# Six buffers of scaled banks instead of four, and a later load of the tower weights

### Which function is being tuned?

```python
# e: [1024, 32 fields, 32 dims], gathered from 32 tables by ids
def _cin_forward(inputs, filters):
    x0 = prev = inputs
    outs = []
    for W in filters:                      # W[0]: [32*32, 128], then [32*128, 128]
        z = jnp.einsum('bhd,bmd->bhmd', x0, prev)
        b, h, m, d = z.shape
        z = z.reshape(b, h * m, d)
        cur = jax.nn.relu(jnp.einsum('bpd,pn->bnd', z, W[0]))
        prev = cur
        outs.append(cur)
    return jnp.sum(jnp.concatenate(outs, axis=1), axis=-1)

z = _cin_forward(e, (filter_0, filter_1))  # [1024, 256]
h = jnp.concatenate([z, dense_ctx], axis=1)
h = jnp.maximum(h @ W_top1 + b_top1, 0.0)
h = jnp.maximum(h @ W_top2 + b_top2, 0.0)
y = h @ W_top3
```

### What does the change do?

The rotation has six buffers, five of their own and a sixth in the place of the raw layer-0 filters `w0_raw`, which are used only at the start. The load of the tower weights waits also for `c0_ready` to count all nine runs of layer 0 (`len(RUNS)`), that is, until ScalarE has written layer 0 of the last chunk.

```diff
-SUMS = 4
+SUMS, SUMS_OWN = 6, 5
...
+        spare_sums = w0_raw[:, 0:(SUMS - SUMS_OWN) * 2 * HPB].rearrange("p (s k x) n -> p s k x n", k=2, x=HPB)
+
+        def sums_of(at):
+
+            x = at % SUMS
+            return scaled_t[:, x] if x < SUMS_OWN else spare_sums[:, x - SUMS_OWN]
...
-        scaled_t = sb("scaled_t", [P, SUMS, 2, HPB, N])
+        scaled_t = sb("scaled_t", [P, SUMS_OWN, 2, HPB, N])
...
             def load_tower():
                 sp.wait_ge(f1_lo, GROUPS1 - len(F1_POOL))
                 sp.wait_ge(f1_lo_pool, len(F1_POOL))
+                sp.wait_ge(c0_ready, len(RUNS))
                 sp.dma_start(wt1_sb, wt1.rearrange("(t p) n -> p t n", p=P)).then_inc(tower_in, 16)
...
-                more = scaled_t[:, at % SUMS, 0:len(banks), first:]
+                more = sums_of(at)[:, 0:len(banks), first:]
...
-                    dst = scaled_t[:, at % SUMS, place]
+                    dst = sums_of(at)[:, place]
```

### What does the profiler show before the change?

The page is one execution under the profiler, slowest core; times in us unless marked ns, Lnnn a source line. Parts: engine busy times, 40 slices in busy tenths (PEclk is TensorE's granted clock), DMA queues, the critical chain, the costliest instruction groups (busy, mean ns, idle before and its releaser), DMA issues. The chain is left out here.

```text
span 259.9 us, 3843 instructions; the slowest of 8 cores (255.4 to 259.9 us)
## 1 busy us (share of the span) xinstructions
PE 242.4 (93%) x1021; PEld 184.6 (71%) x1021; DVE 211.8 (81%) x595; ACT 200.2 (77%) x679; POOL 153.6 (59%) x119
## 2 busy tenths in 40 slices
PE   7698978999994999999989999999969999979997
PEld 6476766888773768886868688768846688748585
DVE  1578999889990999879975999599956999559991
ACT  4367979899746986999489978998559978869711
POOL 5735656545865269845868378825535374979630
PEclk9979999999996799999999999999999999999999
DMA  5337876964982793858583975589963428210000
GB/s 122 102 90 208 199 143 104 276 164 71 252 198 45 159 237 73 169 102 226 116 170 69 224 166 123 105 205 235 225 141 68 71 40 163 52 32 0 0 3 0
DMA packets 19417, 33.45 MB, mean 129 GB/s; under 512 B 2242, under 2 KB 8900, under 8 KB 19396
## 3 DMA queue, kind: packets, MB, share of 16 engines
q0 software_dynamic: 7856, 15.21, 34.0%
q1 hardware_dynamic: 11396, 17.41, 23.0%
q10 hardware_dynamic: 144, 0.59, 0.8%
HBM read 17.61 MB, written 0.92 MB: 71 GB/s over the span
## 5 line engine op out<-in xcount | busy, mean ns | idle before, releaser
L646 DVE SCALAR_TENSOR_TENSOR acc_dve<-ring,ecol,acc_dve 128x128 f32<-128x128 f32 x448 | 122.1, 341 | 26.0 <-PE ring L840 16.1
L484 ACT ACTIVATE scaled_t<-ring,ecol 128x128 f32<-128x128 f32 x384 | 110.0, 407 | 32.8 <-DMA acc_pool<-scaled_t 19.7
L838 PE MATMUL ring<-f1l,c0h 128*128 128x512 f32 x256 | 105.0, 410 | 9.2 <-ACT scaled_t L484 5.7
L840 PE MATMUL ring<-f1h,c0l 128*128 128x512 f32 x256 | 101.8, 398 | 0.0
L839 PE MATMUL ring<-f1h,c0h 128*128 128x512 f32 x256 | 101.8, 398 | 0.0
L838 PEld LDWEIGHTS ring<-f1l,c0h 128*128 128x128 f32 x256 | 48.9, 191 | 31.9 <-ACT scaled_t L484 9.6
L361 POOL TENSOR_TENSOR acc_pool<-acc_pool,scaled_t 128x1024 f32<-128x1024 f32 (+2 forms) x28 | 50.1, 1790 | 22.0 <-DMA acc_pool<-scaled_t 18.3
L359 POOL DMA_DIRECT2D acc_pool<-scaled_t x35 | 36.3, 1045 | 43.8 <-ACT scaled_t L484 39.6
L840 PEld LDWEIGHTS ring<-f1h,c0l 128*128 128x128 f32 x256 | 48.8, 190 | 11.4
L839 PEld LDWEIGHTS ring<-f1h,c0h 128*128 128x128 f32 x256 | 49.0, 191 | 9.8
L484 ACT ACTIVATE acc_pool<-ring,ecol 128x128 f32<-128x128 f32 x128 | 41.5, 405 | 0.0
(11 more groups left out here) (112 smaller groups left out, 177.0 us busy)
## 6 DMA issues: line engine op xcount, KB each, us to landing
acc_pool<-scaled_t POOLq DMA_DIRECT2D x21, 512.0 KB
eshift<-scratch SPq DMA_DIRECT2D x28, 256.0 KB, 5.1
e<-scratch SPq DMA_DIRECT2D x21, 256.0 KB, 5.0
acc_pool<-scaled_t POOLq DMA_DIRECT2D x14, 256.0 KB
w_raw<-in_w SPq DMA_DIRECT2D x8, 256.0 KB, 8.1
scratch<-emb SPq DMA_DIRECT2D x14, 64.0 KB
w_raw<-in_wt SPq DMA_DIRECT2D x1, 768.0 KB
w_raw<-in_w ACTq DMA_DIRECT2D x1, 576.0 KB
```

Of the source, the lines that this page charges most:

```text
L484: one = nc.scalar.activation(into, ring[:, bank, x * N:(x + 1) * N], ACT.Copy, scale=ecol[:, c, k * F + h + x:k * F + h + x + 1])
L646: nc.vector.scalar_tensor_tensor(out=acc, in0=t, scalar=e, in1=acc, op0=ALU.mult, op1=ALU.add).then_inc(mac_done, 1)
L838: pe.matmul(o, ch, f1l[:, h:h + HPB], start=True, stop=False)
L840: pe.matmul(o, cl, f1h[:, h:h + HPB], start=False, stop=True).then_inc(filled, 1)
```

### What were the times without the change?

| | us |
|---|---|
| time before, median of 3 runs (lowest, highest) | 263.74 (263.11, 264.91) |
| the profiled execution's own time | 262.04 |
| span of its slowest core (core 4) | 259.9 |
| spans of the other cores | 255.4 to 259.6 |
| busy: TensorE matmuls | 242.4 (93%) |
| busy: VectorE | 211.8 (81%) |
| busy: ScalarE | 200.2 (77%) |
| busy: GpSimd | 153.6 (59%) |
| DMA queue of the additions and gathers, share of 16 engines | 34.0% |

### Faster or slower?

The kernel now needs 2.9% less time.

| | before | after |
|---|---|---|
| time, median (lowest, highest) | 263.43 us (262.30, 264.91) | 255.51 us (254.27, 256.59) |
| ratio after / before, 95% interval | | 0.971 [0.967, 0.975] |
| the profiled execution's own time | 262.04 us | 255.07 us |
| span of its slowest core (core 4 both times) | 259.9 us | 253.1 us |
| busy VectorE on that core | 211.8 us | 218.8 us |

The kernel is 2.9% faster, 7.9 us by the medians. In some executions of any of these kernels the cores of one die run at a lower granted clock and end some per cent later; these are left out of all ratios here.

The account below looks back on a forecast made before the run. TensorE paces steady chunks at 27.0 us; elsewhere ScalarE's buffer waits on DMA additions hold it. Excesses of 4.2, 1.5 and 3.1 make 8.8 us, less about 2: 7 of 263.7 go, giving 256.7 us, 253.5 to 261.8 (8 in 10).

Parts of the forecast that it names:

- a quiet chunk of 27.0 us: Steady chunk from 155.37 to 182.41 us, taken as TensorE's own pace where nothing else holds it: 27.0 us.
- The first chunk's 4.2 us: Interval between chunk closings from 68.57 to 99.80 us: 4.2 us too long against 27.0, expected to go.
- The two chunks after it: The two intervals up to 155.37 us: together 1.5 us too long against 27.0 each, expected to go.
- The fifth chunk's 3.1 us: Interval from 182.41 to 212.59 us, with the tower load beside stalled additions: 3.1 us too long, expected to go.
- About 2 us are to be taken off for waits that stay: Off the 8.8 us sum: other cores stall less; GpSimd's waits for DMA additions and the last DMA addition (4.52 us) remain.
- The strongest case for the other side: Load moved to 219 us stretches last DMA addition from 4.5 to about 9 us, chunks stay held; near 264 us.

Follow-up runs that it names:

- the control: The full change unaltered, run on the same chip as the kernel with products three banks later in chunk 2: 254.95 us, ratio 0.9739 to the kernel before.

### Why the prediction came out near, and where its terms were off

The measured time, 255.51 us, is 1.2 us under the predicted 256.7 and well inside 253.5 to 261.8. The main cause is the one forecast: ScalarE no longer waits for a buffer of scaled banks that a DMA addition still reads. That wait was 19.7 us on the slowest core and is 1.2 us now, and with the six buffers alone, the load left where it was, the kernel ran at 0.978 [0.9755, 0.9804] of the time before. The later load of the tower weights is a second cause: alone it gave 0.991 [0.9887, 0.9937]. Both together gave 0.971 [0.967, 0.975].

The prediction's sum was made of excesses over a quiet chunk of 27.0 us, a chunk's length being the distance between the GpSimd additions that close the sums of successive chunks. Point by point, on the slowest core:

- *The first chunk's 4.2 us would go.* Only 2.4 us went (31.2 to 28.8). This is the term that was mis-sized most. The prediction followed ScalarE and TensorE and took VectorE for granted. With the stall gone, VectorE reaches its next two products (of shifted embeddings, for a later chunk's layer 0) 5 us earlier, while GpSimd is still adding, and they take 4.40 us instead of 1.28. With all additions of that chunk moved to DMA they took 1.28 us again on every core. That GpSimd's additions lengthen the products is therefore shown. What is left of the excess, 2.3 us over the 26.5 of a quiet chunk now, follows them: in one execution of the kernel after, six cores whose products took 4.4 to 4.7 us had TensorE standing for 2.1 to 2.4 us behind VectorE and an interval of 28.8 to 29.1 us; on one where they took 2.90, it stood 0.5 us in 27.3; on one where they took 1.69, not at all in 26.1. That a kernel rid of this would be faster by as much is not shown: with the additions moved to DMA the time was lost again behind those (0.983 of the time before), and moving the products three banks later gave no gain that could be told from the control (0.971 against 0.974).
- *The two chunks after it would give 1.5 us.* They gave 1.6.
- *The fifth chunk's 3.1 us would go.* 3.8 went (30.2 to 26.4). The prediction named both edits here and did not divide the term. The runs do: the later load alone brought this chunk to 26.8 us in the median of the cores, the buffers alone only to 28.1, from 29.6. While the load ran beside the additions, one of them took 8.0 us from issue to landing with four buffers and 9.6 with six (core 4 of both kernels), and GpSimd's own additions, which wait for it, were late whatever the number of buffers.
- *A quiet chunk takes 27.0 us.* It was not free of waits: it still held 2.1 us of ScalarE's wait for buffers. With six buffers the median chunk is 26.5 us, so the quiet chunk gave back 0.6 us in the median of the cores (0.2 on the slowest), which the sum did not have.
- *About 2 us are to be taken off for waits that stay.* In kind this was right: GpSimd still waits for DMA additions, 13.4 us in all after and 18.3 before in the largest such row. The last DMA addition took 5.5 us instead of 4.5, and the interval before the last closing grew from 21.5 to 23.0 us (21.5 to 22.5 in the median). The buffers alone left that median at 21.5, so the growth came with the moved load, and putting the load behind that addition brought it to 21.8. The strongest case for the other side, that the load would stretch the addition to 9 us and leave the chunks held, had the meeting right and its size wrong: 4.5 to 6.0 us on the cores that show it. The load was issued from 211.7 us on, not at 219, so that it began 6 us ahead of that addition (217.45) and not with it.

The changes on that core add up: 2.4, 1.6, 0.2 and 3.8 us in the five intervals and 0.7 us after the last closing, less 1.4 us in the interval before it and 0.5 us ahead of the first closing, make 6.8 us, the difference of the spans of the two profiled executions (259.9 and 253.1); the medians of all executions are 7.9 us apart. The total came out near partly by luck. The first chunk gave 1.8 us less than forecast; the fifth chunk gave 0.7 more, the quiet chunk 0.2, and the stretch after the last closing 0.7, a term that the sum did not have. In the median of the cores that stretch is 25.8 us before and with the later load alone, and 25.1 with six buffers, with or without the later load; why is not shown. The two losses, 1.4 and 0.5 us, come to about the 2 us taken off.

Part of the first chunk's 2.4 us was the clock. In the kernel before, TensorE stood for 3.3 us near 80 us; this is the stretch from 80 to 85 us of the slowest core (stretch, length, busy time of each engine, granted clock, DMA share, GB/s):

```profile
80.00:85.00 5.00, 3.41 (x8) 2.76 (x9) 0.39 (x2) 4.52 (x17) 4.14 (x2) 0.56 0.12 27
```

and the same stretch after:

```profile
80.00:85.00 5.00, 5.00 (x22) 3.77 (x20) 5.00 (x9) 4.24 (x15) 4.54 (x2) 1.00 0.15 33
```

The granted clock was 0.56 of full speed before, and so in large part at 1.2 GHz, after TensorE had stood; after the change TensorE did not stand in this stretch and the clock was at 2.4 GHz throughout. It is not the main part: on the two cores that kept a mean clock of 1.000 before, the same interval fell from 30.5 to 29.1 and from 30.7 to 29.0 us.

### What carries over to other kernels?

Where a producer waits for the buffer it filled four steps ago, measure how long the slowest consumer holds one, here 8 to 10 us for a DMA addition beside other traffic, and try a depth at which no producer comes back within that time (six did here; five was not tried); then ask which engine arrives earlier for it and whom it meets. A load that has 70 us of slack belongs away from stretches whose transfers gate other engines, and also away from the last such transfer. A chunk that looks quiet is a floor only if the waits in it are none of those that the change takes away.

### What did the runs show of the hardware?

GpSimd's additions held VectorE's products up, operation by operation. On core 4 in the kernel after, GpSimd's additions ran from 80.33 to 82.73 us and from 82.86 to 85.54; VectorE's first product, begun at 81.68, ended at 83.28, and the second, begun at 83.21, ended at 86.09: each ended 0.55 us after the addition that it met, about the 0.6 us that a product is from its successor elsewhere. GpSimd lost little: its second addition took 2.68 us, the first 2.40. VectorE's multiply-adds, which read one operand from PSUM, did not slow: eight of them took 2.16 us from 79.61 us, with GpSimd adding from 80.33, and eight took 2.16 us as well where all additions of the chunk were DMAs. The Trainium skill, in the page "SBUF — State Buffer", section "Who interferes with whom", says that a VectorE instruction with two SBUF inputs contends with a GpSimd instruction that reads SBUF, that the ports they share are an exclusive lock, and that issue order decides who blocks. The trace agrees: both products began while an addition ran, and took 1.60 and 2.88 us, against 0.68 each.

A load on SyncE's queue slowed additions issued from GpSimd's. With six buffers and the load beside it, an addition of the fifth chunk landed 7.9 to 9.6 us after its issue over the eight cores; with the load moved, GpSimd's addition that waits for the one in its place started 5.2 to 6.8 us after that issue, so it took no longer. From 178 to 182 us on core 4 the 16 DMA engines had a busy share of 1.13 with the load there and of 0.29 with it moved. The Trainium skill, in "DMA: Bandwidth & Descriptors", section "Issuing engines are not separate DMA queues", says that DMAs of all issuing engines end on the same 16 DMA engines and interleave; these numbers are in keeping with it.
